# Window attention scores by head in 64-row, 32-column matmul tiles over plain keys

## The diff under test

Keys lie as they come out of the turn in `k_t` (no zeros, one copy by ACT for all 128 rows). Each score matmul serves one head: 64 feature rows, 32 query columns, 64 key columns. Even heads (side 0) write the first PSUM bank, odd heads (side 1) the second; the mask is written by eight matmuls of 64 rows and 32 columns. There is one call for the unit instead of one for each half, and `scored`, `maxed` and `lowered` count sides. DVE copies no keys, and only the 32 columns ahead of the keys are zeroed. The mix reads the probabilities in the new order.

```diff
-        k_bd = sb("k_bd", [P, SEQS, PAIRS, SIDES, WINDOW + TOKENS])
+        k_t = sb("k_t", [P, SEQS, PAIRS, WINDOW + TOKENS])
...
-            def scores(u, half):
+            def scores(u):
...
-                pe.wait_ge(qk_ready[0][half], u + 1)
-                pe.wait_ge(qk_ready[1][half], u + 1)
-                pe.wait_ge(upper_keys_ready[half], u + 1)
+                for half in range(HALVES):
+                    pe.wait_ge(qk_ready[0][half], u + 1)
+                    pe.wait_ge(qk_ready[1][half], u + 1)
...
-                mm(wide_ps[:, half * CHUNK:(half + 1) * CHUNK], spread_b[0:2 * WINDOW, :],
-                   mask_b[0:2 * WINDOW, 0 if tile == 0 else 1, :, :].rearrange("p h j -> p (h j)"),
-                   start=True, stop=False, skip_group_check=True)
-                for pair in range(half * CHUNK_PAIRS, (half + 1) * CHUNK_PAIRS):
+                for w in range(TILE_WINDOWS):
+                    for side in range(SIDES):
+                        feats = slice(side * HEAD_DIM, (side + 1) * HEAD_DIM)
+                        mm(wide_ps[w * WINDOW:(w + 1) * WINDOW, side * CHUNK:(side + 1) * CHUNK],
+                           spread_b[feats, w * WINDOW:(w + 1) * WINDOW],
+                           mask_b[feats, 0 if tile == 0 else 1, :, :].rearrange("p h j -> p (h j)"),
+                           start=True, stop=False, skip_group_check=True)
+                for pair in range(PAIRS):
                     for w in range(TILE_WINDOWS):
                         at = tile * P + w * WINDOW
-                        last = mm(wide_ps[w * WINDOW:(w + 1) * WINDOW, pair * P:(pair + 1) * P],
-                                  q_t[:, u % 2, pair, w * WINDOW:(w + 1) * WINDOW],
-                                  k_bd[:, seq, pair, :, at:at + 2 * WINDOW],
-                                  start=False, stop=True, skip_group_check=True)
-                last.then_inc(scored[half], 1)
+                        for side in range(SIDES):
+                            feats = slice(side * HEAD_DIM, (side + 1) * HEAD_DIM)
+                            to = side * CHUNK + pair * 2 * WINDOW
+                            last = mm(wide_ps[w * WINDOW:(w + 1) * WINDOW, to:to + 2 * WINDOW],
+                                      q_t[feats, u % 2, pair, w * WINDOW:(w + 1) * WINDOW],
+                                      k_t[feats, seq, pair, at:at + 2 * WINDOW],
+                                      start=False, stop=True, skip_group_check=True)
+                            if pair == PAIRS - 1 and w == TILE_WINDOWS - 1:
+                                last.then_inc(scored[side], 1)
...
-                scores(step - 1, 0)
-                scores(step - 1, 1)
+                scores(step - 1)
...
-                av(k_bd[0:HEAD_DIM, seq, pairs, 0, cols], turned_pairs[0:HEAD_DIM], ACT.Copy)\
-                    .then_inc(qk_ready[side][half], 1)
+                av(k_t[:, seq, pairs, cols], turned_pairs, ACT.Copy).then_inc(qk_ready[side][half], 1)
...
-            def take_upper_keys(u, half):
...
-                take_upper_keys(step - 1, 0)
                 turn_probs(step - 2)
...
-                take_upper_keys(step, 1)
                 ff_add(step - 3)
```

More of the change, by code:

```diff
@@ L242, in build @@
         v_projected, v_ready = sem("v_projected"), sem("v_ready")
-        upper_keys_ready, scored, maxed, lowered = (
-            [sem(f"{name}{half}") for half in range(HALVES)] for name in ("upper_keys_ready", "scored", "maxed", "lowered"))
+        scored, maxed, lowered = ([sem(f"{name}{side}") for side in range(SIDES)]
+                                  for name in ("scored", "maxed", "lowered"))
         exped, row_summed, inv_ready = sem("exped"), sem("row_summed"), sem("inv_ready")
@@ L291, in loaded @@
             return 16 * (layer // 2 + 1)
-        ZEROED, MASK_STEPS, WARM_UPS = 9, 3, 21
+        ZEROED, MASK_STEPS, WARM_UPS = 6, 3, 21
         block = ctx.enter_context(nc.Block())
@@ L681, in turn_unit @@
                     pe.wait_ge(qk_ready[1][0], u + 1)
-                    pe.wait_ge(upper_keys_ready[0], u + 1)
                 elif side == 0:
@@ L688, in turn_unit @@
                     pe.wait_ge(qk_ready[1][1], u + 1)
-                    pe.wait_ge(upper_keys_ready[1], u + 1)
                 else:
@@ L698, in turn_unit @@
                 last.then_inc(turned[side][half], 1)
-            def scores(u, half):
+            def scores(u):
                 layer, tile, seq = place_of(u)
-                pe.wait_ge(qk_ready[0][half], u + 1)
-                pe.wait_ge(qk_ready[1][half], u + 1)
-                pe.wait_ge(upper_keys_ready[half], u + 1)
-                if u == 0 and half == 0:
+                for half in range(HALVES):
+                    pe.wait_ge(qk_ready[0][half], u + 1)
+                    pe.wait_ge(qk_ready[1][half], u + 1)
+                if u == 0:
@@ L709, in scores @@
                     pe.wait_ge(a_exped, 2 * A_ITEMS)
[L710 to L719, removed]
-                    pe.wait_ge(mask_ready, MASK_STEPS)
-                mm(wide_ps[:, half * CHUNK:(half + 1) * CHUNK], spread_b[0:2 * WINDOW, :],
-                   mask_b[0:2 * WINDOW, 0 if tile == 0 else 1, :, :].rearrange("p h j -> p (h j)"),
-                   start=True, stop=False, skip_group_check=True)
@@ L724, in scores @@
-                for pair in range(half * CHUNK_PAIRS, (half + 1) * CHUNK_PAIRS):
+                    pe.wait_ge(mask_ready, MASK_STEPS)
+                if u >= 2:
+                    pe.wait_ge(att_ready, u - 1)
+                elif u > 0:
+                    pe.wait_ge(lowered[0], u)
+                    pe.wait_ge(lowered[1], u)
+                for w in range(TILE_WINDOWS):
[5 more added lines that the diff above has]
+                           start=True, stop=False, skip_group_check=True)
@@ L756, in mix @@
                         feats = slice(head * HEAD_DIM, (head + 1) * HEAD_DIM)
-                        probs_of = slice(head * WINDOW, (head + 1) * WINDOW)
+                        at = (s * PAIRS + pair) * WINDOW
+                        probs_of = slice(at, at + WINDOW)
                         last = mm(wide_ps[rows, pair * P:(pair + 1) * P], v_sb[:, SEQS - 1 - seq, tile, feats],
@@ L899, in first_steps @@
                 turn_unit(0, 0, 1)
-                scores(0, 0)
-                scores(0, 1)
+                scores(0)
                 turn_unit(1, 1, 1)
@@ L906, in first_steps @@
                 turn_unit(1, 0, 1)
-                scores(1, 0)
-                scores(1, 1)
+                scores(1)
                 project_v(2)
@@ L917, in first_steps @@
                 turn_unit(2, 0, 1)
-                scores(2, 0)
                 ff_turn_back(0)
-                scores(2, 1)
+                scores(2)
                 ff_up(0)
@@ L933, in last_steps @@
                 turn_unit(22, 0, 1)
-                scores(22, 0)
                 ff_turn(20)
-                scores(22, 1)
+                scores(22)
                 ff_turn_back(20)
@@ L948, in last_steps @@
                 turn_unit(23, 0, 1)
-                scores(23, 0)
                 ff_turn_back(21)
-                scores(23, 1)
+                scores(23)
                 ff_up(21)
@@ L1133, in take_unit @@
                 if u >= 2:
-                    act.wait_ge(scored[half], u - 1)
+                    for read in scored:
+                        act.wait_ge(read, u - 1)
                 pairs = slice(half * CHUNK_PAIRS, (half + 1) * CHUNK_PAIRS)
@@ L1366, in seq_power @@
                 power(seq_rstd[:, :], seq_var[:, :], TILES).then_inc(seq_rstd_done, 1)
-            def zero_keys(seq, side):
-                nc.gpsimd.memset(k_bd[:, seq, :, side, :], 0.0).then_inc(zero_ready, 1)
             nc.gpsimd.memset(band[:, 0, :, :], 0.0).then_inc(zero_ready, 1)
@@ L1374, in _ @@
             ln_power(0)
-            zero_keys(0, 0)
-            zero_keys(0, 1)
             ln_power(1)
-            zero_keys(1, 0)
-            zero_keys(1, 1)
+            nc.gpsimd.memset(k_t[:, :, :, 0:WINDOW], 0.0).then_inc(zero_ready, 1)
             nc.gpsimd.memset(shifted[:, :, 0:1], 0.0).then_inc(zero_ready, 1)
@@ L1992, in first_steps @@
                 sum_squares(1, 0)
-                take_upper_keys(0, 1)
-                take_upper_keys(0, 0)
                 sines(2, 1)
@@ L2001, in first_steps @@
                 row_maxima(0, 1)
-                take_upper_keys(1, 1)
                 lower(0, 1)
-                take_upper_keys(1, 0)
                 row_sums(0)
@@ L2012, in first_steps @@
                 lower(1, 0)
-                take_upper_keys(2, 1)
                 row_sums(1)
@@ L2016, in first_steps @@
                 cosines(3, 1)
-                take_upper_keys(2, 0)
                 sines(3, 1)
@@ L2029, in first_steps @@
                 cosines(3, 0)
-                take_upper_keys(3, 1)
                 ff_gate(0)
@@ L2034, in last_steps @@
             def last_steps():
```

(3 more changed lines are left out.)

## The computation

```python
# x: 16 sequences x 256 tokens x 128; everything float32
x = x + layernorm(full_attention(layernorm(x)))        # 16 heads of 8
y = layernorm(x)
for i in range(6):                                     # 16 heads of 64, windows of 32 tokens
    q, k, v = split(shift_tokens(y) @ Wqkv[i], 3)
    q, k = rotary(l2norm(q) * qs[i]), rotary(l2norm(k) * ks[i])
    # each window of 32 queries sees its own 32 keys and the 32 before, banded mask
    sim = where(mask, -max, 8.0 * einsum('bhwie,bhwje->bhwij', windows(q), look_back(k)))
    y = merge(softmax(sim) @ look_back(v)) @ Wo[i] + y
    a, gate = split(norm(shift_tokens(y)) @ W1[i] + b1[i], 2)
    y = (a * gelu(gate)) @ W2[i] + b2[i] + y
x = x + layernorm(y)
```

## Where the time went without the edit

| what | before |
|---|---|
| three runs | 532.68, 534.77, 536.85 us |
| profiled execution: span of the slowest core | 532.7 us (cores 529.3 to 532.7) |
| PE busy | 481.9 us, 90%, 4865 matmuls |
| DVE busy | 432.7 us, 81% |
| ACT, POOL busy | 334.1 us, 343.6 us |
| score matmuls (L727) | 51.9 us busy, 1536 records |
| the mix of a unit of the first tile, only records of 128 columns (at 107.30 us) | 1.97 us for 32 records, so about 53 ns each behind the first |
| upper key copies (L1839) | 33.3 us busy in 48 copies, 22.8 us idle before them, 22.5 of it for the turn on PE |
| granted TensorE clock, mean | 0.991 on this core |
| start of the normalising on POOL (L1462) in two steps that follow | 306.87 and 324.41 us |

### Profiler output for the unedited kernel

How to read it: one execution, slowest core, us unless ns; L and a number is a source line. 1 busy time by engine, 2 the same in 40 slices (tenths; PEclk the granted TensorE clock), 3 DMA queues, 4 the chain that set the end, 5 groups by cost and what they waited for, 6 DMA issues and landing times.

```text
span 532.7 us, 13191 instructions; the slowest of 8 cores (529.3 to 532.7 us)
## 1 busy us (share of the span) xinstructions
PE 481.9 (90%) x4865; PEld 339.4 (64%) x4865; DVE 432.7 (81%) x678; ACT 334.1 (63%) x574; POOL 343.6 (64%) x408
## 2 busy tenths in 40 slices
PE   7899987889999999999999999999999999989885
PEld 4555544457666666676666666766767667658674
DVE  4888698877997889889978888898788888986623
ACT  3356535366866776677667767776777577665543
POOL 9101367975776877777877668776788677757201
PEclk9999998999999999999999999999999999998999
DMA  8600220110143041141410611312404110110120
GB/s 207 198 2 1 50 80 2 32 45 11 26 105 100 11 113 37 41 131 35 113 45 3 165 39 36 87 36 48 149 11 123 36 25 17 36 41 2 36 50 10
DMA packets 25006, 31.08 MB, mean 58 GB/s; under 512 B 4720, under 2 KB 15728, under 8 KB 24944
## 3 DMA queue, kind: packets, MB, share of 16 engines
q1 hardware_dynamic: 24176, 29.53, 21.3%
q10 hardware_dynamic: 768, 0.72, 0.6%
HBM read 18.18 MB, written 0.26 MB: 35 GB/s over the span
## 4 chain that ended last, share of the span: by engine, by line
POOL 33%; issue 29%; DVE 12%; PE 5%; ACT 4%; SPq 1%; POOLq 0%; DVEq 0%; DMA 0%; ACTq 0%
POOL area L1448 15%; POOL area L1462 7%; DVE area L1825 5%; DVE area L1806 3%; POOL area L1456 2%; PE quad L648 2%; ACT ff_xn L1207 2%; POOL ff_rstd L1349 2%; DVE sumsq L1791 1%; POOL ff_var L1470 1%; POOL newton_b L1419 1%; POOL rnorm L1423 1%; POOL newton_a L1417 1%; POOL bounded L1404 1%; ACT guess L1126 1%
## 5 line engine op out<-in xcount | busy, mean ns | idle before, releaser
L1448 POOL TENSOR_TENSOR area<-area 128x1024 f32<-128x1024 f32 x48 | 113.6, 2366 | 42.5 <-DVE area L1825 40.8
L648 PE MATMUL quad<-w_qkv_sb,shifted 128*128 128x512 f32 x192 | 92.2, 604 | 2.7 <-DVE area L1825 1.5
L1456 POOL TENSOR_TENSOR area<-area,rnorm 128x1024 f32<-128x1024 f32 x48 | 91.5, 1908 | 3.3
L696 PEld LDWEIGHTS rest<-ident_f,area 128*128 128x128 f32 x384 | 43.9, 141 | 40.0 <-issue 27.0
L696 PE MATMUL rest<-ident_f,area 128*128 128x128 f32 x384 | 60.4, 280 | 7.0 <-ACT area L1140 2.3
L1462 POOL TENSOR_TENSOR area<-area,row_inv 128x1024 f32<-128x1024 f32 x24 | 45.7, 1902 | 30.2 <-DVE row_inv L1870 30.2
L1110 ACT ACTIVATE area<-quad 128x1024 f32<-128x1024 f32 x48 | 49.2, 1024 | 19.1 <-PE quad L648 18.6
L1791 DVE TENSOR_REDUCE sumsq<-area 128x16 f32<-128x1024 f32 x48 | 58.1, 1215 | 3.2 <-ACT area L1110 0.6
L1806 DVE TENSOR_TENSOR area<-quad,table 128x1024 f32<-128x1024 f32 x48 | 58.5, 1220 | 0.8 <-ACT area L1110 0.2
L758 PE MATMUL rest<-band,v_sb 128*64 128x128 f32 x768 | 57.6, 283 | 1.5 <-DMA band<-probs_t 1.5
L1825 DVE TENSOR_TENSOR area<-quad,table 128x1024 f32<-128x1024 f32 x48 | 58.3, 1215 | 0.1
(11 more groups left out here) (143 smaller groups left out, 902.1 us busy)
## 6 DMA issues: line engine op xcount, KB each, us to landing
band<-probs_t SPq DMA_DIRECT2D x170, 64.0 KB, 2.0
w_qkv_sb<-in_w_qkv SPq DMA_DIRECT2D x18, 512.0 KB, 7.9
w_o_sb<-in_w_o SPq DMA_DIRECT2D x6, 512.0 KB, 6.4
w_sb<-in_w SPq DMA_DIRECT2D x6, 341.0 KB, 6.7
w_sb<-in_w SPq DMA_DIRECT2D x6, 192.0 KB, 6.3
scales_sb<-in_scales SPq DMA_DIRECT2D x6, 128.0 KB, 5.3
band<-probs_t ACTq DMA_DIRECT2D x10, 64.0 KB, 2.2
area<-in_qk_pad SPq DMA_DIRECT2D x2, 256.0 KB, 4.6
```

What stands on the lines that cost most here:

```text
L648: last = mm(unit_ps[side][:, i * CHUNK:(i + 1) * CHUNK], shifted[:, seq, tile * P:(tile + 1) * P], w_qkv_sb[:, layer % 2, at:at + CHUNK], ...
L696: last = mm(turn_ps[:, i * P:(i + 1) * P], rotated[:, u % 2, side, at:at + P], ident_f[:, :], start=True, stop=True, is_transpose=True)
L1448: tt(rotated[:, u % 2, side, :], rotated[:, u % 2, side, :], by_sin[:, side, :], ALU.add)\
L1456: tt(unit, unit, rnorm[:, side, :].unsqueeze(2).broadcast_to([P, HEADS, HEAD_DIM]), ALU.mult)\
```

## On the chip

Run time went up by 11.0%.

The changed kernel took 593.6 us (591.31 to 594.59 in four runs) against 534.15 us for the kernel before in the same comparison: a ratio of 1.110, 95% interval 1.106 to 1.114. The forecast was 587 us in a range of 552 to 604. With any of these kernels, in some runs the cores of one die show a lower granted clock and a longer time; times and ratios of kernels are those of the other runs.

A forecast was written before the change was run, and what follows sets the result against it. No engine full; a loop through all engines sets the 17.5 us step. A 3.2 us delay over about 20 steps makes 64 us, taken as 52: 587 us, range 552 to 604; slower by over 1% 0.90.

The forecast's parts named there:

- The later start: Scores of the first half wait for the last query copy, ending at 314.83; first row maximum starts 3.2 us late.
- The pace of the scores: PE's 128 new score records: about 26 ns each, 3.4 us, plus about 0.4 us for the masks.
- cut to 52 us in all: 3.2 us over about 20 steps makes 64 us; some slack and a pace slightly better than 26 ns make it 52.
- The two other cases of the prediction: Eight tiles at 13 ns a record: 1.7 us a step, 569 us; only streaming counted: 0.8 us, 551 us.
- DVE's copies gave nothing back: DVE loses two copies of 0.69 us a step, both before waits for other work; almost nothing comes back.

## Looking back

### Why the prediction was right in its total and wrong in two of its terms

The change made the kernel slower, 593.6 against 534.15 us (ratio 1.110); 587 was forecast. The main cause of the loss is that a single call for all scores of a unit waits for the last query copy, so that the first row maximum, which stands on the loop through all engines, starts 1.1 us later in each step, and that TensorE, idle meanwhile and again after the faster scores, then runs the up-projection and part of the mix at the lower clock, another 1.4 us a step. Stops of PE inside the scores add 5.7 us on the slowest core. With the wait for the second half moved back into the call, tiles and layout unchanged, the kernel took 556.9 to 559.1 us: 35 of the 59 us came back. With the late start alone added to the old kernel it took 563.8 us. With the wait moved back and PE's gaps filled by idle matmuls, the steps without a stop took 17.60 and 18.34 us, those of the old kernel within 0.1 us. That the total came near was luck: the pace of the new matmuls was taken too slow, and the clock was left out.

- **The later start was right.** The prediction said that the scores would wait for the query copy and hold up the row maximum and the feed-forward scale behind it. The maximum moved from 8.65 to 9.74 us after the start of the normalising, and now waits 33.9 us in all for PE.
- **The pace of the scores was wrong: 11.4 ns a record and not 26.** From the 26 ns of a 128-row record and from 32 ns in the mix the prediction took about 26 ns for the new records and 3.4 us for 128 of them. They took 1.46 us (1.46 / 128 = 11.4 ns). So the 26 ns before, (1.08 - 0.27) / 31, was no floor of issue. It fits streaming over four tiles: 4 x 26 is about 105 ns a record and tile, and the mix, in two tiles, has 2 x 53 = 106 ns for as many columns. The prediction set the pace of the mix in two tiles against that of the scores in four and carried the result to eight. For eight tiles and half the columns streaming alone would give 26 / 4 = 6.5 ns; the measured pace lies between. Masks and scores together took 1.67 us, not 3.8, and the delay was 1.1 us, not 3.2. The Trainium skill, TensorEngine Tiling (Array Packing), Performance Considerations, puts an overhead of about 60 cycles on each matmul; 11.4 ns is 27 cycles at 2.4 GHz, so for tiles that run side by side the measurement decides against adding it up.
- **The clock was missing.** The prediction kept TensorE at its full level. After 1.31 us idle, 1.65 us of scores and two more waits of 1.17 and 0.55 us, it was granted 0.62 of the clock in the up-projection, which took 2.42 us instead of 1.59, and 0.71 in the mix behind it. Filling these gaps with idle matmuls, with everything else as changed, gave 570.5 us: 23 us back for more work. The Trainium skill, TensorE: Matmul & The Clock Gate, The HAM clock gate, says that the clock follows how busy PE has recently been; by that rule, the trace agrees: with more matmuls in the gaps, the lowest clock of a core rose from 0.925 to 0.978. The old kernel's PE had gaps of 0.32 and 0.58 us at these places and a clock of 1.00. But the gaps alone do not decide it: with idle additions on DVE in place of the copies PE had the same three gaps (1.37, 1.18 and 0.55 us), and most steps kept 1.00.
- **The two errors nearly cancelled.** Forecast was 3.2 us a step, cut to 52 us in all without a row for the cut; measured 2.5 us a step, made of 1.1 for waiting and 1.4 for the clock, 53 us in twenty steps and 6 at the two ends, stops of PE included. The two other cases of the prediction took the length of the scores for the delay: by its own sum, with 0.4 us for the masks, a pace of 13 ns gives 1.5 us a step and not 1.7, and streaming alone gives 0.6 and not 0.8. The measured 1.1 us lies between them, and both totals, 569 and 551 us, were too low for want of the clock. The step was also said to take 17.5 us; the steps alternate between 17.54 and 18.30 us.
- **DVE's copies gave nothing back, as forecast, by the rows.** DVE lost 33 us of work, and the add behind the old copy now waits 63.7 us in all for the down-projection, where the two copies had waited 22.5 us for PE and the add 8.6: what was work is now waiting. With real copies put back the copy ended 0.06 us after the down-projection, so it was off the path in that step too. But that kernel took 619.1 us; 16.4 us of its 25.5 us extra are stops of PE inside the scores, and about 5 us a first row maximum that is 0.23 us later in each step. With idle additions on DVE at the same places, often longer than the copies, the kernel took 596.3 us, but only because the clock stayed high: each step at the full clock was 1.4 us longer than with the gaps filled. That the copies are free in total is thus argued from rows, and not shown by a time.
- **What stays open.** With the wait moved and the gaps filled, the steps were 17.60 and 18.34 us as in the old kernel, yet the kernel took 552.7 us. About 10 us of that are stops inside the score matmuls, with no semaphore named, of 1.2 to 1.9 us on core 1. The new scores are twice as many instructions (the page of the changed kernel shows 53 instruction packets, 0.87 MB, against 39, 0.64 MB), so a late supply of instructions is a candidate. The traces bear it out in time: in the changed kernel and the five variants of it that were run there are 228 stops of over 1 us on eight cores, and each ended 2.1 to 3.3 us after a 16 KB packet of the instruction queue had started (with real copies put back, on core 6, a packet at 355.8 us and a stop from 356.24 to 358.10 us). But in most units a packet came during the scores and PE did not stop, and no run changed the supply alone, so the cause is likely and not shown. Nor is it known why the clock falls in some steps and not in others with the same gaps.

### What to carry to other kernels

When two calls become one, look at what the first of them waited for and who waited for it: the merged call inherits the last wait and the earliest reader. A PE that becomes faster at one place on a loop bound elsewhere only idles there, and the idling can lower its clock for the work that follows. So a new gap can cost twice, by its length and by a stretch at half the clock behind it. Read the clock step by step, as the same gaps cost it in one kernel and not in another. Don't carry the time per record of one tile shape to another as if it were a fixed cost, above all not between different numbers of tiles side by side.

### What the runs showed of the hardware

- Score records of 64 rows, 32 and 64 columns, in eight tiles went at 11.4 ns each (128 in 1.46 us); one lasts 216 ns by itself (median). Eight mask matmuls over 512 bf16 columns, each in a tile of 64 rows and 32 columns, took 0.41 us together, against 0.39 us for one in a tile of 64 rows and 128 columns.
- After waits of PE of 1.31, 1.17 and 0.55 us within a step the granted clock fell, to 0.62 as a mean over the next 2.43 us; with the wait moved back, and waits of 1.18 and 0.55 us, it was 0.50 over a stretch of 2.00 us. With idle matmuls in the gaps it stayed near 1.00, and steps fell from 19.98 to 18.58 us. In a kernel with 1.37, 1.18 and 0.55 us, and idle additions on DVE, it stayed at 1.00 in most steps.
- PE stopped for 1.2 to 2.3 us inside dense runs of small float32 matmuls with no semaphore named, on the cores read: nine times in 400 us with the copies put back, and three times in the whole program (1.4, 2.2 and 2.1 us) on the slowest core of the changed kernel; two extra operations and waits elsewhere changed how often. All 228 stops of over 1 us ended 2.1 to 3.3 us after the start of a 16 KB packet of the instruction queue.
- A DVE addition of 64 x 512 float32 with all operands in SBUF took 0.69 to 2.30 us. The 2.12 us one ran while POOL also worked, and a POOL operation of 1.90 us took 2.40 us (median) in that kernel; the cause was not isolated.
